# Four graph layers on one core: rounded three-pass aggregations in layer 2, and the layer sums handled bank by bank

**Trace summary.** How to read it: one execution, slowest core, us unless ns; L and a number is a source line. 1 busy time by engine, 2 the same in 40 slices (tenths; PEclk the granted TensorE clock), 3 DMA queues, 4 the chain that set the end, 5 groups by cost and what they waited for, 6 DMA issues and landing times.

```text
span 435.4 us, 6492 instructions
## 1 busy us (share of the span) xinstructions
PE 415.9 (96%) x2479; PEld 362.2 (83%) x2479; DVE 335.0 (77%) x708; ACT 248.3 (57%) x375; POOL 11.1 (3%) x29
## 2 busy tenths in 40 slices
PE   7999999999999999999999999999999999898990
PEld 6888888889989889889898886887888888767890
DVE  6889798797786787887887377686787985385896
ACT  7684875753845656656656445214677774135950
POOL 1000000000000000000000000102000000000001
PEclk9999999999999999999999999999999999999996
DMA  8968758548267186274383232246556530000001
GB/s 298 362 201 270 259 181 303 169 139 266 103 212 241 62 276 226 99 261 150 108 261 114 74 128 68 73 146 217 148 164 219 166 126 2 0 2 0 2 2 72
DMA packets 25280, 67.15 MB, mean 154 GB/s; under 512 B 2145, under 2 KB 2209, under 8 KB 25249
## 3 DMA queue, kind: packets, MB, share of 16 engines
q1 hardware_dynamic: 25104, 66.71, 46.5%
q10 hardware_dynamic: 144, 0.02, 0.0%
HBM read 65.94 MB, written 0.79 MB: 153 GB/s over the span
## 4 chain that ended last, share of the span: by engine, by line
PE 87%; DVE 7%; ACT 2%; issue 1%; POOL 1%; DMA 0%; POOLq 0%; DVEq 0%; ACTq 0%
PE heads_ps L1396 27%; PE acc_ps L1424 26%; PE heads_ps L1508 11%; PE acc_ps L1448 4%; PE acc_ps L1396 3%; PE misc_ps L1537 2%; PE heads_ps L1569 2%; PE misc_ps L1455 2%; PE heads_ps L1801 1%; PE misc_ps L1478 1%; PE acc_ps L1688 1%; POOL rstd L814 1%; PE acc_ps L1455 1%; PE acc_ps L1544 1%; PE heads_ps L1779 1%
## 5 line engine op out<-in xcount | busy, mean ns | idle before, releaser
L840 DVE TENSOR_TENSOR w_lo<-w_raw,w_hi 128x2304 fp32r<-128x2304 f32 (+1 forms) x48 | 109.4, 2287 | 19.0 <-ACT w_hi L533 19.0
L533 ACT ACTIVATE w_hi<-w_raw 128x2304 fp32r<-128x2304 f32 (+1 forms) x48 | 91.3, 1909 | 18.0 <-PE heads_ps L1396 13.5
L1396 PE MATMUL heads_ps<-w_hi,xt_hi 128*128 128x512 f32 x216 | 63.5, 357 | 0.0
L1396 PE MATMUL heads_ps<-w_hi,xt_lo 128*128 128x512 f32 x216 | 62.1, 350 | 0.0
L1396 PE MATMUL heads_ps<-w_lo,xt_hi 128*128 128x512 f32 x216 | 61.6, 348 | 0.0
L1424 PE MATMUL acc_ps<-w_hi,z_hi 128*128 128x512 f32 x216 | 47.4, 341 | 0.0
L950 DVE SCALAR_TENSOR_TENSOR z<-heads_ps,bias_one,z 128x256 f32<-128x256 f32 x64 | 27.7, 478 | 24.7 <-ACT z L594 24.7
L1424 PE MATMUL acc_ps<-w_lo,z_hi 128*128 128x512 f32 x216 | 46.5, 337 | 0.0
L1424 PE MATMUL acc_ps<-w_hi,z_lo 128*128 128x512 f32 x216 | 46.4, 337 | 0.0
L1424 PEld LDWEIGHTS acc_ps<-w_lo,z_hi 128*128 128x128 f32 x216 | 36.8, 188 | 4.8
L1424 PEld LDWEIGHTS acc_ps<-w_hi,z_lo 128*128 128x128 f32 x216 | 36.8, 188 | 4.8
(11 more groups left out here) (215 smaller groups left out, 676.3 us busy)
## 6 DMA issues: line engine op xcount, KB each, us to landing
w_raw<-in_L_gnn_W SPq DMA_DIRECT2D x32, 1152.0 KB, 5.7
w_raw<-in_L_gnn_W SPq DMA_DIRECT2D x16, 768.0 KB, 4.5
homes<-in_L_gnn_a_src SPq DMA_DIRECT2D x9, 384.0 KB, 4.9
homes<-in_L_gnn_a_dst SPq DMA_DIRECT2D x9, 384.0 KB, 6.1
w_raw<-in_L_gnn_W SPq DMA_DIRECT2D x6, 384.0 KB, 6.1
xb<-in_L_gnn_b SPq DMA_DIRECT2D x6, 384.0 KB, 4.8
homes<-in_L_gnn_att_src SPq DMA_DIRECT2D x4, 256.0 KB, 4.6
homes<-in_L_gnn_att_dst SPq DMA_DIRECT2D x4, 256.0 KB, 5.8
```

The lines of the kernel that those rows point to most:

```text
L533: act.activation(w_hi[:, u % SLOTS, 0:size], w_raw[:, u % RAWS, 0:size], ACT.Copy).then_inc(split_hi, 1)
L840: dve.tensor_tensor(w_lo[:, j, 0:size], w_raw[:, u % RAWS, 0:size], w_hi[:, j, 0:size].bitcast(F32), ALU.subtract).then_inc(split_lo, 1)
L1396: ins = pe.matmul(to[:, q:q + size], x_part[:, k, tile_k], w_part[:, o + q:o + q + size], start=opens and not (shared and t == 1 and n == ...
```

**Old kernel.**

| what | before |
|---|---|
| time, median of 3 runs | 437.07 us (436.56 to 437.16) |
| the profiled execution's own time | 437.15 us |
| its span | 435.4 us |
| granted TensorE clock, mean | 0.992 |
| TensorE busy (matmul) | 415.9 us, 96% of the span |
| VectorE busy | 335.0 us, 77% |
| ScalarE busy | 248.3 us, 57% |
| TensorE's share of the chain that ended last | 87% |
| clearing of `acc_ps` before layer 0's sums, 3 matmuls | 0.69 us |
| last turn of attention in layer 2 (L1478) begins | 356.48 us |
| end of VectorE's work on that attention (L938) | 355.89 us |

**Task.**

```python
def gat_layer(x, W, a_s, a_d, b, edge_index, concat):
    n = x.shape[0]
    H, C = a_s.shape
    h = (x @ W).reshape(n, H, C)
    src, dst = (edge_index[0], edge_index[1])
    alpha_s = jnp.einsum('nhc,hc->nh', h, a_s)
    alpha_d = jnp.einsum('nhc,hc->nh', h, a_d)
    e = jax.nn.leaky_relu(alpha_s[src] + alpha_d[dst], NEG_SLOPE)
    m = jax.ops.segment_max(e, dst, num_segments=n)
    e = jnp.exp(e - m[dst])
    denom = jax.ops.segment_sum(e, dst, num_segments=n)
    alpha = e / (denom[dst] + EPS)
    msg = h[src] * alpha[:, :, None]
    out = jax.ops.segment_sum(msg, dst, num_segments=n)
    out = out.reshape(n, H * C) if concat else out.mean(axis=1)
    return out + b
...
x = _layernorm(x + L0(x))   # gat_layer with 8 heads of 768, elu, gat_layer with 1 head of 768
x = _layernorm(x + L1(x))   # graph convolution: A_norm (x W) + b
x = _layernorm(x + L2(x))   # loops added; 4 heads of 512, elu, 1 head of 768
x = _layernorm(x + L3(x))   # 12 heads of 64 with shared W, a residual product, relu
```

**Modification.**

`parted` is the list of heads whose aggregation takes three passes of rounded parts. Layer 2's four heads join it; they now need `h_low` (512 columns per tile) and `at_low` on VectorE, placed in its list as the diff shows, and their scores are read from PSUM. The two sums are taken out of it: their scores and their hi and lo parts are now made bank by bank (`part`, `rest`, `high_sum`, `sum_low`). The zeroing matmuls (`clear_sums`) go; the first product of each layer opens the banks with `start`. In layer 3, the score copies on VectorE wait for the product, and the feature copies on ScalarE wait for the score copies; before, it was the other way round.

```diff
 
-        parted = [*range(2, H0 + 1), H0 + H2 + 1]
+        parted = [*range(2, H0), *range(H0 + 1, H0 + H2 + 1)]
...
 
+        def sum_bank(b, part):
+
+            return part[:, 0, :, :].rearrange("p t d -> p (t d)")[:, b * BANK:(b + 1) * BANK]
...
 
-                def high_sum(t):
-
-                    act.wait_ge(scores_ready, 2 * T * a + 2 * t + 2)
-                    act.activation(h_hi[:, h_home(a), t, :], acc_ps[:, t * D:(t + 1) * D], ACT.Copy)\
-                        .then_inc(h_copied, 1)
+                def high_sum(b):
+
+                    if b < 2:
+                        act.wait_ge(part_scored, 2 * n + 2 * b + 2)
+                    if b:
+                        act.wait_ge(scores_ready, 2 * T * a + 2 * b)
+                    act.activation(sum_bank(b, h_hi), acc_ps[:, b * BANK:(b + 1) * BANK], ACT.Copy).then_inc(sum_copied, 1)
 
                 high_sum(0)
+                high_sum(1)
                 for d in range(T):
                     act.wait_ge(logit_masked, a * T + d + 1)
                     act.activation(logit[:, d, :], logit[:, d, :], ACT.Prelu, bias=score_dst[:, d:d + 1],
...
                     if d == 0:
-                        high_sum(1)
+                        high_sum(2)
...
                 for b in range(2):
-                    act.wait_ge(ft3_done, 2 * t + b + 1)
+
+                    act.wait_ge(score3_ready, 2 * t + b + 1)
...
 
-            def whole_ps(a, t):
-                return h_ps(L0, a, t) if a < H0 else acc_ps[:, t * D:(t + 1) * D]
+            def head_of(a):
+                return (L0, a) if a < H0 else (L2, a - H0 - 1)
+
+            def copies_to(a, t):
+                return a * T + t + 1 if a < H0 else T * H0 + turn_of(L2, a - H0 - 1, t)
 
             def h_low(a, t):
-                dve.wait_ge(h_copied, a * T + t + 1)
-                dve.tensor_tensor(h_lo[:, h_home(a), t, :], whole_ps(a, t), h_hi[:, h_home(a), t, :].bitcast(F32),
-                                  ALU.subtract).then_inc(h_lo_ready, 1)
+                L, i = head_of(a)
+                dve.wait_ge(h_copied, copies_to(a, t))
+                dve.tensor_tensor(h_lo[:, h_home(a), t, 0:L.width], h_ps(L, i, t),
+                                  h_hi[:, h_home(a), t, 0:L.width].bitcast(F32), ALU.subtract).then_inc(h_lo_ready, 1)
 
             def at_low(a):
                 dve.wait_ge(at_ready, heads_to(a))
                 dve.tensor_tensor(at_lo[:, :, :].rearrange("p s n -> p (s n)"), misc_ps[:, :],
                                   at_hi[:, :, :].bitcast(F32).rearrange("p s n -> p (s n)"), ALU.subtract).then_inc(at_lo_ready, 1)
 
+            def sum_low(a, b):
+                dve.wait_ge(sum_copied, 3 * seconds.index(a) + b + 1)
+                dve.tensor_tensor(sum_bank(b, h_lo), acc_ps[:, b * BANK:(b + 1) * BANK],
+                                  sum_bank(b, h_hi).bitcast(F32), ALU.subtract).then_inc(sum_lo_ready, 1)
+
             def second_scores(a):
 
                 n = seconds.index(a)
...
                 vectors = att_vec[:, a % 2, :, :]
-                shared = slice(0, D - BANK)
-                rest = slice(D - BANK, D)
+                split = D - BANK
                 dve.wait_ge(vec_landed[a % 2], 32 * (a // 2 + 1))
-                dve.wait_ge(sum_done, T * n + 1)
-                for e in range(2):
-                    dve.tensor_tensor_reduce(product[:, e, shared], acc_ps[:, D:2 * BANK], vectors[:, e, shared],
-                                             1.0, 0.0, ALU.mult, ALU.add, part_score[:, e:e + 1]).then_inc(part_scored, 1)
-                for e, score in enumerate((score_src, score_dst)):
-                    dve.wait_ge(part_scored, 2 * n + e + 1)
-                    dve.tensor_tensor_reduce(product[:, e, :], acc_ps[:, 0:D], vectors[:, e, :],
-                                             1.0, 0.0, ALU.mult, ALU.add, score[:, 0:1]).then_inc(scores_ready, 1)
-                h_low(a, 0)
-                dve.wait_ge(sum_done, T * (n + 1))
-                for e, score in enumerate((score_src, score_dst)):
-                    dve.wait_ge(scores_ready, a * 2 * T + e + 1)
-                    dve.tensor_tensor_reduce(product[:, e, rest], acc_ps[:, 2 * BANK:3 * BANK], vectors[:, e, rest],
-                                             1.0, part_score[:, e:e + 1], ALU.mult, ALU.add, score[:, 1:2])\
-                        .then_inc(scores_ready, 1)
+
+                def part(t, cols, at):
+                    for e in range(2):
+                        if t:
+                            dve.wait_ge(part_scored, 4 * n + e + 1)
+                        dve.tensor_tensor_reduce(product[:, e, cols], acc_ps[:, at], vectors[:, e, cols], 1.0, 0.0,
+                                                 ALU.mult, ALU.add, part_score[:, t, e:e + 1]).then_inc(part_scored, 1)
+
+                def rest(t, cols, at):
+                    for e, score in enumerate((score_src, score_dst)):
+                        dve.wait_ge(part_scored, 4 * n + 2 * t + e + 1)
+                        if t:
+                            dve.wait_ge(scores_ready, a * 2 * T + e + 1)
+                        dve.tensor_tensor_reduce(product[:, e, cols], acc_ps[:, at], vectors[:, e, cols], 1.0,
+                                                 part_score[:, t, e:e + 1], ALU.mult, ALU.add, score[:, t:t + 1])\
+                            .then_inc(scores_ready, 1)
+
+                dve.wait_ge(sum_done, 3 * n + 1)
+                part(0, slice(0, BANK), slice(0, BANK))
+                dve.wait_ge(sum_done, 3 * n + 2)
+                rest(0, slice(BANK, D), slice(BANK, D))
+                part(1, slice(0, split), slice(D, 2 * BANK))
+                sum_low(a, 0)
+                sum_low(a, 1)
+                dve.wait_ge(sum_done, 3 * n + 3)
+                rest(1, slice(split, D), slice(2 * BANK, 3 * BANK))
 
             def scores(a, width, t):
                 if t == 0:
                     dve.wait_ge(vec_landed[a % 2], 32 * (a // 2 + 1))
-                h = h_raw[:, h_home(a), t, 0:width]
-                if a < H0:
-                    dve.wait_ge(h_copied, a * T + t + 1)
-                    if a in parted:
-                        h = whole_ps(a, t)
-                else:
-                    dve.wait_ge(h_copied, T * (H0 + 1) + turn_of(L2, a - H0 - 1, t))
+                L, i = head_of(a)
+                h = h_ps(L, i, t) if a in parted else h_raw[:, h_home(a), t, 0:width]
+                dve.wait_ge(h_copied, copies_to(a, t))
                 for e, score in enumerate((score_src, score_dst)):
                     if t:
                         dve.wait_ge(scores_ready, a * 2 * T + e + 1)
...
-                h_low(a, 1)
+                sum_low(a, 2)
                 tile_weights(1)
                 for d in range(T):
...
 
             u += 7
             scores(H0 + 1, C2, 0)
+            h_low(H0 + 1, 0)
             low_half(u)
             scores(H0 + 1, C2, 1)
+            h_low(H0 + 1, 1)
             dve.wait_ge(absent_ready, 2)
             softmax_max(H0 + 1, looped)
             low_half(u + 1)
             head_count(L2, 0, looped)
             scores(H0 + 2, C2, 0)
+            h_low(H0 + 2, 0)
             scores(H0 + 2, C2, 1)
+            at_low(H0 + 1)
+            h_low(H0 + 2, 1)
             softmax_max(H0 + 2, looped)
             low_half(u + 2)
             head_count(L2, 1, looped)
             elu(L2, 0)
             low_half(u + 3)
+            at_low(H0 + 2)
             scores(H0 + 3, C2, 0)
+            h_low(H0 + 3, 0)
             scores(H0 + 3, C2, 1)
+            h_low(H0 + 3, 1)
...
             low_half(u + 5)
             head_count(L2, 2, looped)
             elu(L2, 1)
             low_half(u + 6)
+            at_low(H0 + 3)
             scores(H0 + 4, C2, 0)
+            h_low(H0 + 4, 0)
             low_half(u + 7)
             scores(H0 + 4, C2, 1)
+            h_low(H0 + 4, 1)
             add_bias(2)
             low_half(u + 8)
             elu_sum(L2, 2, 0)
...
             low_half(u + 9)
+            at_low(H0 + 4)
             z_low(L2, 2, 1)
...
                 for b in range(2):
-                    dve.wait_ge(ft3_ready, 2 * t + b + 1)
-                    ins = dve.tensor_copy(score3[:, t, :, b * HG:(b + 1) * HG].rearrange("p e (k c) -> p e k c", c=2),
-                                          wide_ps(t, b)[:, :, P:WIDE].rearrange("p k (e c) -> p e k c", e=2))
-            ins.then_inc(score3_ready, 1)
+                    dve.wait_ge(ft3_done, 2 * t + b + 1)
+                    dve.tensor_copy(score3[:, t, :, b * HG:(b + 1) * HG].rearrange("p e (k c) -> p e k c", c=2),
+                                    wide_ps(t, b)[:, :, P:WIDE].rearrange("p k (e c) -> p e k c", e=2))\
+                        .then_inc(score3_ready, 1)
...
                     elif k == 0 and L is L2 and i >= 2:
-                        pe.wait_ge(h_copied, T * L.att + turn_of(L, i - 1, t))
```

(39 more changed lines are left out.)

**Estimate beforehand.** The prediction took TensorE to bound layers 0 and 2, its chain of waits there without gaps. From 437.1 us it took 6.0 us of gains and added 7.5 us of costs: 438.6 us, range 435.8 to 441.0.

**Outcome.** New time over old: 1.011, so slower.

| kernel | time, median | ratio to before, 95% interval |
|---|---|---|
| before, in the same comparison | 437.12 us (436.56 to 437.25) | |
| changed | 441.84 us (441.73 to 441.92) | 1.011 (1.0093 to 1.0128) |

A forecast was written before the change was run, and what follows sets the result against it.

The forecast's parts named there:

- Gains outside layer 2's heads: On TensorE's path: clearings 1.4 us, layer 2's sum about 1.5, shorter lo splits 0.3, a layer 3 feature copy 0.50.
- the clearings: On TensorE: both clearings of the sum banks go, saving 1.4 us.
- the handling of layer 2's sum: Bank 0 is scored and split while TensorE still multiplies, so later work starts about 1.5 us earlier.
- shorter splits in both softmaxes: A shorter lo split in both softmaxes gives 0.3 us.
- layer 3's order: In layer 3, one feature copy of 0.50 us leaves the path.
- Shorter aggregations: Layer 2's heads: three rounded passes take 2.88 us instead of 3.46 us per head; four heads save 2.3 us.
- The first two stops: Layer 2's third feature product waits for head 1's lo parts: tile 0 starts 4.2 us late, second tile adds about 1.9.
- The third stop: In layer 2, VectorE's four extra splits before the last attention is ready bring about 1.4 us more.
- The lowered clock: A lowered clock after TensorE's 5 us idle would push the time up; no size given.
- The rival, that other engines would get ahead and absorb stops: VectorE and ScalarE get ahead; TensorE's later order absorbs the last stall and part of the second: 435.5 us; faster 0.17.

The follow-up runs named there:

- the kernel with the 2.29 us stop: Against the changed kernel: lo split of head 1's first tile in layer 2 put before head 0's softmax, head 1's scores read from its rounded part; 436.26 us.

**Why the prediction was right in its direction and too low.**

The main cause of the outcome: in layer 2, the product that makes head 2's features may start only when VectorE has made the lo part of head 1's features in the same bank, and VectorE's list has this split behind a weight half, head 0's softmax and head 1's scores. TensorE stood idle 5.10 us for it, and then ran at a clock granted at 0.57 for a stretch. With this one split moved ahead of the softmax, the kernel took 436.26 us in place of 441.84 us. (Head 1's scores were then read from the rounded part, since the bank is given back before they are made.)

The forecast had this mechanism. The step that failed is a term of its sum: it put the slower clock behind the stop at nothing, and that clock cost about 2 us.

The terms, each as it was forecast and as it was measured:

- **Gains outside layer 2's heads, 3.7 us forecast.** They were the clearings 1.4 us, the handling of layer 2's sum 1.5, shorter splits in both softmaxes 0.3, and layer 3's order 0.5. Right: with these parts alone the kernel took 433.71 us against 437.16 us, 3.45 us less. The clearings were 0.69 and 0.70 us in the trace before, and the way from layer 2's last product to the spread of scores shrank from 2.57 to 1.04 us. The shorter splits gave nothing: from the spread of the scores to the second group of messages the chain had 5.85 and 5.87 us in the two second attentions before, and 5.87 and 5.86 us after. About as much, 0.27 us, came instead from the way into the first of them, where the spread followed the last product after 0.94 us in place of 1.21.
- **Shorter aggregations, 2.3 us.** Right by the trace: three rounded passes took 24 matmuls of 256 columns and 2.88 us for a head of four blocks, the single plain pass 16 records and 3.46 us.
- **The first two stops, 4.2 + 1.9 = 6.1 us.** Close in sum, 5.10 + 1.31 = 6.4 us, in part by luck, since one came out longer and the other shorter. The first was counted from the product's old start at 312.27 us, which lay behind a clearing of 0.70 us. That clearing was gone and had been booked as a gain, yet here its 0.70 us went into waiting: 4.2 + 0.7 = 4.9 us. That the whole trace ran 0.92 us earlier changed nothing, for VectorE was as much earlier as TensorE (head 1's scores at 313.71 us in place of 314.63 us). Why the second was 0.6 us shorter is open, for its 1.9 us came without a working.
- **The third stop, 1.4 us.** Right in cause and near in size: 1.65 us before the last turn of attention. The forecast put it down to four extra splits on VectorE but did not show how they make 1.4 us; VectorE's list has six of them between 333 us and that attention, 0.61 us each, so that count does not explain the size. With an addition of bias and x on VectorE, 1.74 us, moved behind the last head's softmax, the stop was gone and the kernel took 440.32 us.
- **The lowered clock, 0 us in the sum.** This is the step that failed. The forecast said a lowered clock after the 5 us idle would push the time up, but gave it no price. The idle time did lower it: 0.58 and 0.57 granted over 312 to 320 us, part of it at the lower of the two levels, 1.2 GHz, and the 15 matmuls behind the stop took 5.41 us in place of 3.45 us, 1.96 us more, of which 0.22 us came without any slower clock. With TensorE kept busy by matmuls of zeros through the same wait, the clock stayed at 1.00, the 15 matmuls took 3.67 us and the kernel 439.74 us, 2.1 us less than the changed one. The Trainium skill, in "TensorE: Matmul & The Clock Gate", part 1 (the HAM clock gate), says that the array falls back to 1.2 GHz after idle time and that activity releases it; the trace agrees.
- **The rival, that other engines would get ahead and absorb stops, to 435.5 us.** It did not happen. VectorE's timeline has no wait from 333 to 366 us, so it could not make up what it was behind; in the kernel before it had waited 2.27 and 0.88 us in the same work.

The sum with measured terms: 437.1 - 3.45 - 2.3 + 6.4 + 1.65 + 1.96 = 441.4 us, against 441.84 us. The rest, 0.4 us, may be what a stop breaks up: neighbouring groups of matmuls overlap by 0.16 to 0.25 us in the timeline. For the first stop this is already in the 1.96 us; the two others end two more such overlaps. No run separates this.

What falls as an explanation is that the three passes, or the 12 added splits on VectorE (0.61 us each, 7.3 us together), are too dear as such. With the same passes and splits in another order, head 1's two splits ahead of its scores (then read from the rounded part) and the bias after the last softmax, the kernel took 433.05 us, level with the plain single pass (433.71 us; their intervals overlap). By the trace the passes save 2.3 us there, and one stop of 1.05 us for head 1's scores takes part of it back; where the other 0.6 us went is not shown.

**What to carry to other kernels.**

When a buffer's release is moved from one engine's copy to another engine's later step, look up where that step stands in the second engine's list, and sum up all that stands ahead of it: that, not the duration of the step, is what the waiting engine pays. When the sum gives TensorE a stop of some microseconds, price the slower matmuls behind it as a term of their own (here about 2 us behind a stop of 5.10 us). An engine that is idle 20% of the time on average, as VectorE was here, can still be full in the stretch that matters (here from 333 to 366 us), so moving one unhurried instruction past the urgent ones can pay: an addition of 1.74 us moved so gave 1.5 us.

**What was not expected of the hardware.**

- A stop of 5.10 us cost 7.1 us: the first matmuls of 512 columns behind it began 0.43 us apart, the later ones 0.23 us apart. From TensorE's timeline of the changed kernel (start us, us, engine, line, operation):

```profile
315.76 0.77 PE L1433 MATMUL heads_ps<-w_hi,xt_hi 128*128 128x512 f32 x1 [5.10 <-DVE h_parts L876]
...
317.61 0.63 PE L1433 MATMUL heads_ps<-w_lo,xt_hi 128*128 128x512 f32 x1
318.03 0.63 PE L1433 MATMUL heads_ps<-w_hi,xt_lo 128*128 128x512 f32 x1
...
319.85 0.39 PE L1433 MATMUL heads_ps<-w_lo,xt_hi 128*128 128x512 f32 x1
320.07 0.40 PE L1433 MATMUL heads_ps<-w_hi,xt_lo 128*128 128x512 f32 x1
```

- In the traced executions, stops of 1.31, 1.65 and 2.29 us left the clock at 1.00 in the stretches of 4 us that hold them. But of the kernel with the 2.29 us stop, five of ten executions had a mean granted clock of 0.986 to 0.988 in place of 0.990 or 0.991 and took about 1.4 us longer. None of them was traced, so whether that stop lowered the clock there stays open.
- Matmuls of zeros held the clock: with 20 of them in the 5.10 us stop it was 1.00 in all four stretches from 308 to 324 us.
- Reading 512 columns of features from PSUM for a score took VectorE 0.68 to 0.69 us, the same as from SBUF before.
